# Two fetched tiles in 32 replaced by products with one-hot columns, in layers two and three of a graph network

## The chip, the core and the metric

One core of a Trainium2 chip runs the kernel. Its engines are TensorE (PE, with weight loads shown apart as PEld), VectorE (DVE), ScalarE (ACT), GpSimd (POOL) and SyncE (SP). The metric is the time on the device in microseconds (us), the median of several runs; lower is better.

## The reference

A graph of 12,500 nodes with 64 features and 212,500 edges, sorted by destination. Four layers follow one another, each on the normalised features `h`; layers two and three, the last two, are what the change touches:

```python
neigh = segment_sum(feat[edge_src], edge_dst, num_segments=N_NODES)      # layer two
h = (1.0 + eps[0]) * feat + neigh
h = maximum(h @ W1 + b1, 0.0) @ W2 + b2
...
agg = segment_sum(x[src], dst, num_segments=N_NODES)                     # layer three
mean = agg / maximum(cnt, 1.0)[:, None]
out = relu(mean @ W_l.T + b_l + x @ W_r.T)
```

In both, the row of each edge's source is looked up and the rows are summed by destination.

## The kernel before, in words

Edges are cut into tiles of 128 (P), eight tiles (K) make a step, four steps (RING) make a turn. A layer has 208 steps, 52 turns (TURNS). `edge_sums` (L1680) does both layers; its loops are written for each engine and run beside one another, tied by semaphores.

- GpSimd (`gather_rows`, L1272): for each step `s = 4 i + r` it waits until the step four before is summed (`seg_done`) and the indices are in (`idx_in[r]`), then issues one indirect DMA for each tile (L1280), which reads 128 rows of the table in HBM into `rows_of[:, r, k, :]`.
- SyncE (`load_indices`, L1263): loads the next turn's indices of slot `r` as soon as that slot's rows have landed.
- VectorE: for each step it subtracts the step's window base from the destinations (`rel`, L1751), compares with a row of numbers kept in PSUM (`hot`, L1718, one-hot columns for a window of 80 nodes), and adds the step's sums to the accumulator in SBUF (L1762). A step whose destinations reach past the window does further rounds (L1763). In layer two it adds the node's own features once a turn (`add_own`, L1726).
- TensorE: for each step it waits for the one-hot columns and the landed rows, then sums eight tiles with f32 products (L1835); once a turn it transposes two blocks of nodes (L1808), in layer three it also multiplies them (L1815).
- ScalarE copies these blocks (L1782, L1792).

`hold` is a wait followed by an increment of a semaphore that nobody waits for. `first_loop_last` and `first_then_loop` write the first turn (and the last) out and loop over the others. `h_nm` is the whole normalised table in SBUF in f32, 98 blocks (JU) of 128 nodes by 64 features; before, the layers read it from HBM.

The counting stage at the start (L431, L434, L558) makes bf16 one-hot columns on VectorE from two inputs in SBUF and multiplies them on TensorE; layer zero (L795 to L835) mixes f32 and bf16 products.

Of the kernel before, what the change touches and what calls it, by code (L numbers as in the profile page):

```python
# [5 lines left out]
ALU = mybir.AluOpType  # L6
# [6 lines left out]
P = 128  # L13
# [39 lines left out]
LANDED = 16 * K  # L53
LAST_TILES = -(-N_EDGES // P) - (SUPERS - 1) * K
# [34 lines left out]
def gnn_kernel(nc, x_in, src_steps, src_rows, src_cols, dst_cols, edge_t, w0bd, w1ab, w1c, w2x, wihx, whx,  # L89
               w21, b21, w22, b22, eps_in, wl3, wr3b, out):  # L90
    with ExitStack() as ctx:
# [1180 lines left out]
        def gather_rows(pool, layer, table, dest, landed, used):  # L1272

            for i in first_loop_last(pool, TURNS):
                for r in range(RING):
# [3 lines left out]
                    for k in range(tiles_of(s)):  # L1279
                        pool.indirect_dma_start(  # L1280
# [399 lines left out]
        def edge_sums(layer, table):  # L1680

            with ExitStack() as ph:
                rows_of = sb(ph, f"h_rows{layer}", [P, RING, K, F])
                rel = sb(ph, f"rel{layer}", [P, K])
                hot = sb(ph, f"hot{layer}", [P, 2, K, W])
# [8 lines left out]
                if layer == 3:  # L1694
# [4 lines left out]
                                                 "own_kept"))  # L1699
                landed = [sem(f"l{layer}_landed{r}") for r in range(RING)]  # L1700
# [3 lines left out]
                with nc.Block() as block:  # L1704
                    @block.sync
                    def _(sp):
                        load_indices(sp, landed)

                    @block.gpsimd
                    def _(pool):  # L1710
                        pool.wait_ge(table_stored, 16 * CHUNKS * layer)
                        gather_rows(pool, layer, table, rows_of, landed, seg_done)

                    @block.vector
                    def _(dve):
                        def one_hots(b, offsets):

                            return dve.tensor_tensor(hot[:, b, :, :], ps_iota[:, 0:1, 0:W].to_broadcast([P, K, W]),  # L1718
                                                     offsets[:, :, None].to_broadcast([P, K, W]), ALU.is_equal)
# [19 lines left out]

                        if layer == 3:  # L1740
                            dve.memset(h_pair_t[F:F + 1, :], 1.0).then_inc(ones_set, 1)
                        dve.memset(acc_t[:, :], 0.0).then_inc(cleared, 1)
                        dve.wait_ge(iota_set, 1)
                        dve.wait_ge(cleared, 1)
                        for i in first_then_loop(dve, TURNS):
                            for r in range(RING):
                                s = RING * i + r
                                b = r % 2
                                base, more = window_parts_of(s, dve)
                                hold(dve, hot_ready, s)  # L1750
                                dve.tensor_scalar(rel[:, :], dstf[:, bass.ds(s * K, K)], base_all[:, bass.ds(s, 1)],  # L1751
                                                  None, ALU.subtract).then_inc(rel_ready, 1)

                                hold(dve, seg_done, s - 1)
                                hold(dve, rel_ready, s + 1)
                                one_hots(b, rel).then_inc(hot_ready, 1)
# [6 lines left out]
                                with dve.If(more > 0):  # L1763
# [3 lines left out]
                                    with dve.Fori(0, more) as w:  # L1767
                                        dve.tensor_scalar(rel[:, :], rel[:, :], -float(W), None, ALU.add)
                                        dve.drain()
                                        one_hots(b, rel).then_inc(segx_hot, 1)  # L1770
# [3 lines left out]
                                        dve.drain()  # L1774

                    if layer == 2:
                        @block.scalar
                        def _(act):

                            for i in first_then_loop(act, TURNS):  # L1780
# [4 lines left out]
                    if layer == 3:  # L1785
                        @block.scalar
                        def _(act):

                            for i in first_then_loop(act, TURNS):
# [13 lines left out]
                    def _(pe):  # L1803
# [6 lines left out]

                        def own_terms(i):
# [9 lines left out]
                        for i in first_loop_last(pe, TURNS):  # L1821
                            for r in range(RING):
# [7 lines left out]
                                more = word % PACK  # L1830
                                pe.wait_ge(hot_ready, s + 1)
                                need(pe, acc_done, s - 1)
                                pe.wait_ge(landed[r], LANDED * i + 16 * tiles_of(s))
                                for k in range(K):
                                    last = pe.matmul(ps_seg[0:F, b, 0, 0:W], rows_of[:, r, k, :], hot[:, b, k, :],  # L1835
# [226 lines left out]
```

## Time and profile before

| what | value |
|---|---|
| median of 3 runs | 9300.19 us (9296.57 to 9307.69) |
| the profiled execution | 9287.68 us |
| its span | 9285.9 us |
| busy share of the span | PE 53%, PEld 49%, DVE 39%, ACT 18%, POOL 71% |
| mean granted TensorE clock | 0.562 of 2.4 GHz |

Busy time is what an engine spent in instructions; the bracket behind a row is the idle time just before it and what ended it ("issue": nothing that the profile shows). The granted clock 0.50 is 1.2 GHz, 1.00 is 2.4 GHz. Layer two runs from about 5010 to 7082 us of the span, layer three from about 7160 to 9245.

### The profile page before, as it was taken

The page shows a single profiled execution, that of the slowest core. Times are in us where ns is not written, and L with a number is a line of the kernel's source. Part 1 is how long each engine was busy: PE and PEld are TensorE (multiplying, and loading weights), DVE is VectorE, ACT ScalarE, POOL GpSimd, SP SyncE. Part 2 cuts the span into 40 slices and gives each one's busy share as a digit, 9 for nine tenths or more (in the row PEclk, how much of TensorE's full clock was granted, in tenths as well). Part 3 has the DMA queues.
Part 4 walks back from the last instruction along what each step waited for, and adds up shares of the span by engine and source line. Part 5 has one row for each costly group of instructions (what it writes and reads, how often), then busy time and mean ns, then how long its engine had stood idle before and what let it go on. Part 6 is the DMA issues. An engine that isn't in the chain of part 4 may idle for free. (4 is left out here: it accounts for less than half of the span.)

```text
span 9285.9 us, 146205 instructions
## 1 busy us (share of the span) xinstructions
PE 4939.3 (53%) x31445; PEld 4522.1 (49%) x31446; DVE 3637.8 (39%) x7396; ACT 1679.1 (18%) x4855; POOL 6573.0 (71%) x6906
## 2 busy tenths in 40 slices
PE   6888888888676767667665222222223222222223
PEld 5777777777566666666664222222223222222223
DVE  9888888888654333333334111111113111111112
ACT  4455555555540000000002000000001000000000
POOL 3677777777427777777775777777774777777777
PEclk6666666666775555555556555555556555555555
DMA  8122222222552222222211111111111111111111
GB/s 330 53 55 54 55 54 55 54 55 54 169 155 51 44 43 43 43 44 43 43 40 27 27 27 27 27 27 27 27 27 32 27 27 27 27 27 27 27 27 37
DMA packets 529193, 478.54 MB, mean 52 GB/s; under 512 B 366106, under 2 KB 370348, under 8 KB 526813
## 3 DMA queue, kind: packets, MB, share of 16 engines
q0 software_dynamic: 212608, 218.99, 11.3%
q1 hardware_dynamic: 314328, 254.96, 9.7%
q14 instruction: 295, 2.41, 0.1%
q10 hardware_dynamic: 1925, 1.58, 0.1%
q8 instruction: 37, 0.61, 0.0%
HBM read 332.70 MB, written 142.29 MB: 51 GB/s over the span
## 5 line engine op out<-in xcount | busy, mean ns | idle before, releaser
L1280 POOL DMA_INDIRECT h_rows<-h_tab,idx x3322 | 3134.0, 943 | 1115.2 <-issue 1011.8
L1835 PE MATMUL ps_seg<-hot,h_rows 128*64 128x80 f32 x6656 | 987.1, 343 | 3022.5 <-DMA h_rows<-h_tab,idx 2949.0
L1835 PEld LDWEIGHTS ps_seg<-hot,h_rows 128*64 128x64 f32 x6656 | 896.1, 227 | 3132.8 <-issue 2281.3
L917 POOL DMA_INDIRECT sorted_tab<-msg,row_at x1661 | 1590.4, 957 | 663.2 <-issue 499.6
L1280 POOL DMA_INDIRECT a_rows<-a_tab,idx x1661 | 1567.2, 944 | 533.8 <-issue 505.7
L1762 DVE TENSOR_TENSOR acc_t<-acc_t,ps_seg 64x80 f32 x416 | 95.6, 230 | 3025.7 <-PE ps_seg L1835 3025.7
L807 PE MATMUL ps_at<-next_at,lo_t 128*128 128x98 f32 x3328 | 1035.9, 408 | 326.7 <-ACT next_at L870 260.8
L807 PEld LDWEIGHTS ps_at<-next_at,lo_t 128*128 128x128 f32 x3328 | 762.4, 283 | 378.0 <-issue 212.3
L835 PE MATMUL ps_msg<-u_win,hot_t 128*128 128x64 f32 x3328 | 832.7, 346 | 7.5 <-DVE hot_t L740 7.5
L1451 PE MATMUL ps_seg<-hot,act_rows 128*65 128x80 f32 x3328 | 492.2, 342 | 544.7 <-ACT act_rows L1524 544.7
L835 PEld LDWEIGHTS ps_msg<-u_win,hot_t 128*128 128x128 f32 x3328 | 768.4, 284 | 12.2 <-DVE hot_t L740 11.6
L1484 PE MATMUL ps_pre<-ends_w,ends_of 113*128 113x64 f32 x3328 | 727.2, 410 | 66.8 <-DVE ends_of L1394 66.8
L1484 PEld LDWEIGHTS ps_pre<-ends_w,ends_of 113*128 113x128 f32 x3328 | 709.9, 323 | 78.6 <-DVE ends_of L1394 76.9
L1451 PEld LDWEIGHTS ps_seg<-hot,act_rows 128*65 128x65 f32 x3328 | 448.9, 229 | 591.8 <-issue 591.8
L870 ACT ACTIVATE next_at<-ps_next 128x98 f32<-128x98 f32 x1665 | 419.3, 252 | 912.3 <-PE ps_next L795 834.3
L1429 DVE TENSOR_TENSOR pre<-ps_pre,a_rows 128x512 f32<-128x512 f32 x208 | 143.7, 691 | 869.7 <-DMA a_rows<-a_tab,idx 837.4
L1524 ACT ACTIVATE act_rows<-pre 128x512 f32<-128x512 f32 x208 | 130.9, 629 | 1950.9 <-DVE pre L1429 1950.9
L713 DVE SCALAR_TENSOR_TENSOR dup<-lo_row,lo_f,ps_const 128x128 bf16<-128x128 bf16 x1664 | 446.3, 340 | 0.3 <-DMA lo_row<-lo_tab 0.3
L795 PE MATMUL ps_next<-one_hi,one_lo 128*128 128x98 bf16 x1664 | 422.8, 254 | 22.2 <-ACT next_at L870 8.1
L813 PE MATMUL ps_at<-one_hi,dup 128*128 128x98 bf16 x1664 | 429.0, 258 | 0.0
L1782 ACT ACTIVATE h_pair<-h_nm 128x128 f32 (+1 forms) x52 | 16.1, 309 | 2003.2 <-PE ps_pair L1808 1999.8
L1718 DVE TENSOR_TENSOR hot<-ps_iota,rel 128x640 f32<-128x640 f32 x416 | 342.9, 824 | 68.5 <-DVE rel L1751 19.7
(227 smaller groups left out, 7259.4 us busy)
## 6 DMA issues: line engine op xcount, KB each, us to landing
sorted_tab<-acc_t SPq DMA_DIRECT2D x16, 4030.0 KB
landed_rows<-sorted_tab SPq DMA_DIRECT2D x124, 520.0 KB
lo_row<-lo_tab SPq DMA_DIRECT2D x209, 256.0 KB
h_rows<-h_tab,idx POOLq DMA_INDIRECT x3322
ends_of<-edge_t SPq DMA_DIRECT2D x208, 132.0 KB
sorted_tab<-msg,row_at POOLq DMA_INDIRECT x1661
a_rows<-a_tab,idx POOLq DMA_INDIRECT x1661
idx<-src_steps SPq DMA_DIRECT2D x624, 4.0 KB, 1.7
```

Source lines behind the costliest of these rows:

```text
L713: dve.scalar_tensor_tensor(out=dup[:, b, k, :], in0=lo_row[:, b, k * P:(k + 1) * P], scalar=lo_f[:, bass.ds(s * K + k, 1)], in1=ps_const[: ...
L795: pe.matmul(ps_next[:, 0:JU], one_lo[:, b, k, :], one_hi[:, b, k, :], start=False, stop=False, skip_group_check=True).then_inc(next_added, 1)
L807: pe.matmul(ps_at[:, h, q, 0:JU], lo_t[:, b, k, :], next_at[:, k % 2, :], start=True, stop=False, skip_group_check=True)
L813: pe.matmul(ps_at[:, h, q, 0:JU], dup[:, b, k, :], one_hi[:, b, k, :], start=False, stop=True, skip_group_check=True).then_inc(at_done, 1)
L835: last = pe.matmul(ps_msg[:, b, k, :], hot_t[:, b, k, :], u_win[:, r, :], start=(k == 0), stop=(k == K - 1), skip_group_check=True)
L870: nc.scalar.activation(next_at[:, k % 2, :], ps_next[:, 0:JU], ACT.Copy).then_inc(next_kept, 1)
L917: pool.indirect_dma_start(sorted_tab[:, :], bass.IndirectOffsetOnAxis(ap=row_at[:, r, k:k + 1], axis=0), msg[:, r, k, :], None).then_inc(s ...
L1280: pool.indirect_dma_start(dest[:, r, k, :], None, table[:, :], bass.IndirectOffsetOnAxis(ap=idx[:, r, k:k + 1], axis=0)).then_inc(landed[r ...
L1451: last = pe.matmul(ps_seg[0:F + 1, b, 0, 0:W], act_rows[:, b, k, :], hot[:, b, k, :], start=(k == 0), stop=(k == K - 1))
L1484: last = pe.matmul(ps_pre[:, b, k, :], ends_of[:, r, k, :], ends_w[:, r, :], start=(k == 0), stop=False, skip_group_check=True)
L1718: return dve.tensor_tensor(hot[:, b, :, :], ps_iota[:, 0:1, 0:W].to_broadcast([P, K, W]), offsets[:, :, None].to_broadcast([P, K, W]), ALU ...
L1835: last = pe.matmul(ps_seg[0:F, b, 0, 0:W], rows_of[:, r, k, :], hot[:, b, k, :], start=(k == 0), stop=(k == K - 1))
```

## The change

In each turn but the first, tiles 6 and 7 of step `r = 2` (FOUND = 2, FOUND_K = 6, FOUND_R = 2) are not fetched. Their rows are found one turn ahead. The table is split once in each layer into three bf16 parts that add up to the f32 value (`h_parts`: ScalarE makes the high part, VectorE the two others). For each of the two tiles TensorE multiplies 98 one-hot matrices (128 nodes by 128 edges) with the 98 blocks of 192 columns and accumulates in PSUM; VectorE adds the three parts into the place where the fetched rows would have landed. The 98 matrices come in 7 blocks of 14 (FOUND_PARTS, FOUND_W), so 14 blocks a turn: four in each of steps 0 to 2, two in step 3. In the first turn seven lie in each of steps 2 and 3, the last turn finds nothing. The step's one-hot columns `hot` are made a step ahead and have four buffers in place of two.

```diff
-        def load_indices(sp, landed):
-            with sp.Fori(1, TURNS) as i:
+        def load_indices(sp, landed, load_codes):
+            load_codes(1)
+            for i in first_loop_last(sp, TURNS):
...
+                    load_codes(i + 1)
                 for r in range(RING):
                     s = RING * i + r
-                    hold(sp, landed[r], LANDED * i)
+                    hold(sp, landed[r], (LANDED - 16 * FOUND) * i + 16 * FOUND if r == FOUND_R else LANDED * i)
...
                     for k in range(tiles_of(s)):
+                        if (r, k) in found and not (isinstance(i, int) and i == 0):
+                            continue
                         pool.indirect_dma_start(
...
-                rel = sb(ph, f"rel{layer}", [P, K])
-                hot = sb(ph, f"hot{layer}", [P, 2, K, W])
+                rel = sb(ph, f"rel{layer}", [P, RING, K])
+                hot = sb(ph, f"hot{layer}", [P, RING, K, W])
...
+                window_of = sb(ph, f"window_of{layer}", [P, FOUND, P], BF16)
+                window_no = sb(ph, f"window_no{layer}", [P, JU, 2], BF16)
+                node_hot = sb(ph, f"node_hot{layer}", [P, 2, FOUND_W, P], BF16)
+                h_parts = sb(ph, f"h_parts{layer}", [P, JU, 3 * F], BF16)
+                ps_found = psum(ph, f"ps_found{layer}", [P, FOUND, 512])
...
+                def split_in(i, r):
+                    return (2 * r, 2 * r + 1) if isinstance(i, int) and i == 0 and r < 2 else ()
+                def found_in(i, r):
+                    every = [(n, c) for n in range(FOUND) for c in range(FOUND_PARTS)]
+                    if isinstance(i, int) and i == TURNS - 1:
+                        return ()
+                    if isinstance(i, int) and i == 0:
+                        return every[FOUND_PARTS * (r - 2):FOUND_PARTS * (r - 1)] if r >= 2 else ()
+                    return every[4 * r:4 * r + 4]
+                def high_parts(act):
+                    for g in range(4):
+                        nc.scalar.activation(h_parts[:, js, 0:F], h_nm[:, js, :], ACT.Copy).then_inc(parts_high, 1)
...
+                        def load_codes(i):
+                            hold(sp, codes_placed, i - 1)
+                            sp.dma_start(codes_i[:, 0, :], codes_of[at, FOUND_K * P:(FOUND_K + FOUND) * P].to_broadcast([P, FOUND * P])
+                                         ).then_inc(codes_in, 16)
...
+                        def split_parts(g):
+                            dve.wait_ge(parts_high, g + 1)
+                            dve.tensor_tensor(mid, h_nm[:, js, :], high, ALU.subtract).then_inc(parts_step, 1)
+                            dve.tensor_tensor(rest, h_nm[:, js, :], high, ALU.subtract).then_inc(parts_step, 1)
+                            dve.wait_ge(parts_step, 3 * g + 2)
+                            dve.tensor_tensor(low, rest, mid, ALU.subtract).then_inc(parts_step, 1)
+                        def place_codes(i):
+                            hold(dve, codes_in, 16 * i + 16)
+                            hold(dve, nodes_ready, FOUND * FOUND_PARTS * i)
+                            dve.tensor_scalar(codes_i[:, 1, :], codes_i[:, 0, :], P - 1, None, ALU.bitwise_and).then_inc(codes_step, 1)
+                            dve.tensor_scalar(codes_i[:, 2, :], codes_i[:, 0, :], 7, None, ALU.arith_shift_right).then_inc(codes_step, 1)
+                            hold(dve, codes_step, 5 * i + 2)
+                            dve.tensor_copy(codes_f[:, 0:2, :], codes_i[:, 1:3, :]).then_inc(codes_step, 1)
+                            hold(dve, codes_step, 5 * i + 3)
+                            dve.tensor_scalar(codes_f[:, 2, :], codes_f[:, 0, :], pidx[:, 0:1], None, ALU.is_equal).then_inc(codes_step, 1)
+                            hold(dve, codes_step, 5 * i + 4)
+                            dve.scalar_tensor_tensor(out=window_of.rearrange("p n e -> p (n e)"), in0=codes_f[:, 1, :], scalar=1.0,
+                                                     in1=codes_f[:, 2, :], op0=ALU.add, op1=ALU.mult).then_inc(codes_step, 1)
+                            hold(dve, codes_step, 5 * i + 5)
+                            dve.sem_inc(codes_placed, 1)
+                        def node_columns(i, n, c):
+                            at = FOUND * FOUND_PARTS * i + FOUND_PARTS * n + c
+                            hold(dve, nodes_used, at - 1 if n or c else at)
+                            dve.tensor_tensor(node_hot[:, (FOUND_PARTS * n + c) % 2, :, :].rearrange("p w (e k) -> p w e k", k=2),
+                                window_no[:, c * FOUND_W:(c + 1) * FOUND_W, None, :].to_broadcast([P, FOUND_W, P // 2, 2]),
+                                window_of[:, n, :].rearrange("p (e k) -> p e k", k=2)[:, None, :, :]
+                                .to_broadcast([P, FOUND_W, P // 2, 2]), ALU.is_equal).then_inc(nodes_ready, 1)
+                        def hot_columns(r, s):
+                            dve.tensor_scalar(rel[:, r, :], dstf[:, bass.ds(s * K, K)], base_all[:, bass.ds(s, 1)],
+                                              None, ALU.subtract).then_inc(rel_ready, 1)
+                            hold(dve, seg_done, s - RING + 1)
+                            hold(dve, rel_ready, s + 1)
+                            one_hots(r).then_inc(hot_ready, 1)
...
+                        hot_columns(0, 0)
+                        for i in first_loop_last(dve, TURNS):
                             for r in range(RING):
                                 s = RING * i + r
                                 b = r % 2
+                                for g in split_in(i, r):
+                                    split_parts(g)
+                                for n, c in found_in(i, r):
+                                    if n == 0 and c == 0:
+                                        place_codes(i)
+                                    node_columns(i, n, c)
                                 base, more = window_parts_of(s, dve)
-                                hold(dve, hot_ready, s)
-                                dve.tensor_scalar(rel[:, :], dstf[:, bass.ds(s * K, K)], base_all[:, bass.ds(s, 1)],
-                                                  None, ALU.subtract).then_inc(rel_ready, 1)
-                                hold(dve, seg_done, s - 1)
-                                hold(dve, rel_ready, s + 1)
-                                one_hots(b, rel).then_inc(hot_ready, 1)
+                                hold(dve, hot_ready, s + 1)
+                                if not (isinstance(s, int) and s == SUPERS - 1):
+                                    hot_columns((r + 1) % RING, s + 1)
                                 if layer == 2 and r == 3:
                                     add_own(i)
...
+                                if (FOUND - 1, FOUND_PARTS - 1) in found_in(i, r):
+                                    hold(dve, found_done, FOUND * i + FOUND)
+                                    hold(dve, seg_done, RING * i + FOUND_R + 1)
+                                    for n in range(FOUND):
+                                        dve.tensor_reduce(rows_of[:, FOUND_R, FOUND_K + n, :],
+                                                          ps_found[:, n, 0:3 * F].rearrange("p (c f) -> p f c", c=3), AX_X,
+                                                          ALU.add).then_inc(found_kept, 1)
...
+                        def find_rows(i, n, c):
+                            at = FOUND * FOUND_PARTS * i + FOUND_PARTS * n + c
+                            hold(pe, nodes_ready, at + 1)
+                            if c == 0:
+                                hold(pe, found_kept, FOUND * i)
+                            for w in range(FOUND_W):
+                                j = c * FOUND_W + w
+                                last = pe.matmul(ps_found[:, n, 0:3 * F], node_hot[:, (FOUND_PARTS * n + c) % 2, w, :],
+                                                 h_parts[:, j, :], start=(j == 0), stop=(j == JU - 1))
+                            last.then_inc(nodes_used, 1)
...
+                                for n, c in found_in(i, r):
+                                    find_rows(i, n, c)
                                 pe.wait_ge(hot_ready, s + 1)
                                 need(pe, acc_done, s - 1)
-                                pe.wait_ge(landed[r], LANDED * i + 16 * tiles_of(s))
+                                if r == FOUND_R:
+                                    hold(pe, found_kept, FOUND * i)
+                                    pe.wait_ge(landed[r], (LANDED - 16 * FOUND) * i + LANDED)
+                                else:
+                                    pe.wait_ge(landed[r], LANDED * i + 16 * tiles_of(s))
```

## Rows read from the trace of the kernel before

**Rows 1.** Groups by line, shapes apart: name, shapes, count | busy us, mean ns | idle.

```profile
L1280 POOL DMA_INDIRECT h_rows<-h_tab,idx x3322 | 3134.0, 943 | 1115.2 <-issue 1011.8 <-DMA h_tab<-h_nm 103.4
...
L726 DVE TENSOR_REDUCE at_f<-picked 128x4 f32<-128x392 f32 x416 | 233.5, 561 | 60.8
...
L729 DVE CAST row_at<-at_f 128x4 int32<-128x4 f32 x416 | 82.0, 197 | 60.8
...
L204 DVE TENSOR_TENSOR h_nm<-x_nm,st 128x1792 f32<-128x1792 f32 x1 | 2.0, 2024 | 0.0
```

**Rows 2.** Stretches, in layer two: us, busy us of PE, PEld, DVE, ACT, POOL, clock, DMA.

```profile
5100.00:6000.00 900.00, 227.76 (x1488) 198.29 (x1489) 129.14 (x314) 7.11 (x23) 680.26 (x722) 0.50 0.15 27
```

**Rows 3.** Timeline of one step, layer two: start, duration, engine, line, names, idle before.

```profile
6008.40 0.94 POOL L1280 DMA_INDIRECT h_rows<-h_tab,idx  x1 [0.30 <-issue]
...
6009.69 2.37 PE L1835 MATMUL ps_seg<-hot,h_rows 128*64 128x80 f32 x16 [7.55 <-DMA h_rows<-h_tab,idx]
...
6012.36 0.23 DVE L1762 TENSOR_TENSOR acc_t<-acc_t,ps_seg 64x80 f32 x1 [6.89 <-PE ps_seg L1835]
...
6014.02 0.30 DVE L1751 TENSOR_SCALAR rel<-dstf,base_all 128x8 f32 x1 [1.43 <-issue]
```

**Rows 4.** Timeline of the counting stage, TensorE's bursts and VectorE's one-hot columns.

```profile
91.63 0.92 PE L558 MATMUL ps_deg<-one_hi,one_lo 128*128 128x98 bf16 x16 [0.56 <-DVE one_hi L434]
93.65 0.91 PE L558 MATMUL ps_deg<-one_hi,one_lo 128*128 128x98 bf16 x16 [1.11 <-DVE one_hi L434]
...
97.69 1.39 PE L558 MATMUL ps_deg<-one_hi,one_lo 128*128 128x98 bf16 x16 [1.12 <-DVE one_hi L434]
...
101.51 1.22 DVE L431 TENSOR_TENSOR one_lo<-iota_k,src_lo 128x2048 bf16<-128x2048 bf16 x1
102.64 0.97 DVE L434 TENSOR_TENSOR one_hi<-iota_k,hi_b 128x1568 bf16<-128x1568 bf16 x1
...
103.76 1.47 PE L558 MATMUL ps_deg<-one_hi,one_lo 128*128 128x98 bf16 x16 [0.56 <-DVE one_hi L434]
```

**Rows 5.** Stretches where the clock changes, columns as in rows 2.

```profile
94.00:98.00 4.00, 1.77 (x34) 1.52 (x32) 4.00 (x5) 4.00 (x36) 4.00 (x1) 0.98 0.92 389
...
300.00:2400.00 2100.00, 1751.20 (x11372) 1634.27 (x11371) 1702.99 (x3850) 1093.51 (x3050) 1557.40 (x1627) 0.65 0.21 54
...
1517.00:1518.00 1.00, 1.00 (x9) 1.00 (x8) 1.00 (x5) 0.00 (x0) 0.70 (x2) 0.60 0.11 33
...
1520.00:1521.00 1.00, 0.31 (x3) 0.10 (x1) 0.87 (x2) 0.49 (x3) 0.90 (x1) 1.00 0.74 168
1521.00:1522.00 1.00, 0.21 (x1) 0.21 (x2) 1.00 (x2) 1.00 (x3) 0.80 (x1) 0.61 0.49 149
...
2496.00:2500.00 4.00, 1.96 (x16) 1.69 (x16) 2.61 (x6) 1.94 (x8) 1.45 (x2) 1.00 0.77 257
```

**Rows 6.** Timeline in layer one: VectorE's addition, its next operation, and a fetch.

```profile
2906.74 0.23 DVE L1365 TENSOR_TENSOR acc_t<-acc_t,ps_seg 65x80 f32 x1 [1.37 <-PE ps_seg L1451]
2907.57 0.46 DVE L1355 TENSOR_SCALAR rel<-dstf,base_all 128x8 f32 x1 [0.59 <-issue]
...
2907.09 0.94 POOL L1280 DMA_INDIRECT a_rows<-a_tab,idx  x1 [0.30 <-issue]
```

**Rows 7.** Timeline: GpSimd's operations beside VectorE's with two inputs in SBUF.

```profile
75.39 74.44 POOL L357 CAST acc_t<-acc_t 104x2048 bf16<-104x2048 int32 x1 [58.82 <-DVE acc_t L463]
...
147.99 0.15 DVE L468 TENSOR_SCALAR eps<-eps 128x1 f32<-128x1 f32 x1
...
4968.31 2.43 DVE L219 SCALAR_TENSOR_TENSOR h_nm<-h_nm,st 128x2048 f32<-128x2048 f32 x1
...
4968.67 2.65 POOL L1638 TENSOR_TENSOR mix<-mix,new 128x256 f32<-128x256 f32 x1
...
4973.45 0.72 POOL L1638 TENSOR_TENSOR mix<-mix,new 128x256 f32<-128x256 f32 x1
```

More of the change, by code:

```diff
@@ L53 @@
 LANDED = 16 * K
+FOUND = 2
+FOUND_R, FOUND_K = 2, K - FOUND
+FOUND_PARTS = 7
+FOUND_W = JU // FOUND_PARTS
 LAST_TILES = -(-N_EDGES // P) - (SUPERS - 1) * K
@@ L1706, in _ @@
                     def _(sp):
-                        load_indices(sp, landed)
+                        codes_of = src_rows.rearrange("c h e -> (c h) e")
+                        def load_codes(i):
+                            hold(sp, codes_placed, i - 1)
+                            at = bass.ds(nc.s_assert_within(RING * i + FOUND_R, 0, SUPERS - 1,
+                                                            skip_runtime_bounds_check_because="turns end with the last step")
+                                         if not isinstance(i, int) else RING * i + FOUND_R, 1)
+                            sp.dma_start(codes_i[:, 0, :], codes_of[at, FOUND_K * P:(FOUND_K + FOUND) * P].to_broadcast([P, FOUND * P])
+                                         ).then_inc(codes_in, 16)
+                        load_indices(sp, landed, load_codes)
                     @block.gpsimd
@@ L1711, in _, with one_hots @@
                         pool.wait_ge(table_stored, 16 * CHUNKS * layer)
-                        gather_rows(pool, layer, table, rows_of, landed, seg_done)
+                        gather_rows(pool, layer, table, rows_of, landed, seg_done, [(FOUND_R, FOUND_K + n) for n in range(FOUND)])
                     @block.vector
                     def _(dve):
-                        def one_hots(b, offsets):
-                            return dve.tensor_tensor(hot[:, b, :, :], ps_iota[:, 0:1, 0:W].to_broadcast([P, K, W]),
-                                                     offsets[:, :, None].to_broadcast([P, K, W]), ALU.is_equal)
+                        def one_hots(r):
+                            return dve.tensor_tensor(hot[:, r, :, :], ps_iota[:, 0:1, 0:W].to_broadcast([P, K, W]),
+                                                     rel[:, r, :, None].to_broadcast([P, K, W]), ALU.is_equal)
@@ new lines, in split_parts @@
+                        def split_parts(g):
+                            js = slice(part_bounds[g], part_bounds[g + 1])
+                            rest = h_rest[:, 0:js.stop - js.start, :]
+                            high, mid, low = (h_parts[:, js, c * F:(c + 1) * F] for c in range(3))
+                            dve.wait_ge(parts_high, g + 1)
+                            need(dve, parts_step, 3 * g)
+                            dve.tensor_tensor(mid, h_nm[:, js, :], high, ALU.subtract).then_inc(parts_step, 1)
+                            dve.tensor_tensor(rest, h_nm[:, js, :], high, ALU.subtract).then_inc(parts_step, 1)
+                            dve.wait_ge(parts_step, 3 * g + 2)
+                            dve.tensor_tensor(low, rest, mid, ALU.subtract).then_inc(parts_step, 1)
@@ L1742, in _ @@
                         dve.memset(acc_t[:, :], 0.0).then_inc(cleared, 1)
-                        dve.wait_ge(iota_set, 1)
+                        dve.wait_ge(iota_set, 2)
                         dve.wait_ge(cleared, 1)
-                        for i in first_then_loop(dve, TURNS):
+                        hot_columns(0, 0)
+                        for i in first_loop_last(dve, TURNS):
                             for r in range(RING):
@@ L1842, in _ @@
                                         for k in range(K):
-                                            last = pe.matmul(ps_seg[0:F, b, 0, 0:W], rows_of[:, r, k, :], hot[:, b, k, :],
+                                            last = pe.matmul(ps_seg[0:F, b, 0, 0:W], rows_of[:, r, k, :], hot[:, r, k, :],
                                                              start=(k == 0), stop=(k == K - 1))
```

36 lines of the change are left out of this document (32 added, 4 removed).

## The prediction

> **What bounds the kernel now.** I began with the groups by line [rows 1]. The fetches of layers two and three are GpSimd's costliest group: 3322 of them, 943 ns each, with 1115.2 us idle before them, of which 103.4 us is the start of the two layers. The reader is to see a period: 0.943 + (1115.2 - 103.4)/3320 = 1.248 us a fetch, 32 x 1.248 = 39.9 us a turn, and 52 turns make each layer 2.08 ms. Next, busy time by stretch [rows 2]: in 900 us of layer two GpSimd is at work for 680, TensorE for 228 at the granted clock 0.50 (1.2 GHz, the lower of its two levels), VectorE for 129. Last, the timeline of one step [rows 3]: TensorE's sums take 2.37 us and stood idle 7.55 us before them, released by a landing. So in these layers GpSimd sets the time, 102 of the 104 turns are touched, and TensorE has about 29 us of a turn to spare, VectorE 34.
>
> **What is removed.** From turn 1 on, step r = 2 of each turn issues six fetches instead of eight: 2 x 51 x 2 = 204 fetches. At 1.248 us that is 254.6 us, or 2.50 us a turn, provided that GpSimd still sets the pace, which would then be 30 x 1.248 = 37.4 us.
>
> **What is added on TensorE.** Per turn 2 x 98 = 196 products of 192 bf16 columns, in 14 blocks of 14. The bursts of the counting stage are of that kind [rows 4]: 16 products of 98 columns took 1.47 us. They fit one column a cycle: 1.31 us at 1.2 GHz, and 0.16 of tail. At the high level 16 took 0.91: 0.65 of columns, the tail, and some 6 ns a product. So 192 columns cost 160 ns low and 86 ns high, a block 2.24 or 1.20 us, the turn's 14 blocks 31.4 or 16.8 us. The sums stay: 4 x 2.37 = 9.5 us low, taken as half that high.
>
> **What is added on VectorE.** A block's columns are 1792 elements. The rows have 2048 in 1.22 us and 1568 in 0.97 [rows 4], so 1.09 us, 15.3 us a turn. With two buffers a block's columns wait for the block but one before, so at the high level each pair costs 1.20 + 0.16 + 0.15 + 1.09 + 0.15 = 2.75 us (0.15 us is VectorE's end to TensorE's start in those rows). The first two blocks of a step don't wait, so I take 1.3 us a block, 18.2 us a turn.
>
> **The gap between steps.** VectorE makes the next step's columns only after it has added the last sums. From the end of the sums: 0.30 us to the addition and 0.23 for it [rows 3], the branch, 1.09 for the first columns, 0.15 to TensorE. The branch with its waits is 0.59 us in layer one [rows 6]; where a window is read as well and the loop turns it is 1.43 [rows 3]. The new columns stand ahead of that reading, so I take 0.5, near the first. That is 2.27 us. Before r = 0 come the loop (0.4), two reductions of 192 elements (392 take 561 ns, so 0.35 each) and the five steps on the codes, each waiting for the one before. Those last: from 1.2 us (five at the 197 ns of the smallest row) to 3.3 (five at 561 and five waits of 0.1), I take 2.2, since 256 and 512 elements lie between [rows 1]. So 5.6 us, and 3 x 2.27 + 5.6 = 12.4 us a turn in which TensorE has no blocks.
>
> **TensorE's turn.** At the low level throughout 12.4 + 31.4 + 9.5 = 53.3 us; at the high 12.4 + 18.2 + 4.8 = 35.4, under GpSimd's 37.4. So the granted clock decides. With a share h of the working time high, the 40.9 us of low work take 40.9/(1 + 0.78 h). GpSimd's 37.4 is reached at h = 0.82, today's 39.9 at 0.62. The rows bound h [rows 5]: in layer zero, with TensorE busy 83%, the clock averages 0.65, so 30% high; each step ends with it idle, the clock falls there (0.61 in the microsecond with 0.21 busy), and rises only about 6 us into the next dense stretch. Against that, the counting stage held the high level from 91.6 to about 98 us with bursts of 0.91 us and 1.11 us of idleness [rows 4], and at 2496 us it is 1.00 with TensorE busy 1.96 of 4 us. The new blocks are the counting stage's kind, unbroken for 5 to 9 us, then a 2.27 us gap. I take one fall a turn, at the 5.6 us gap, and a second in every third turn; at some 5 us until it rises that is 7 us of 26 low, h = 0.73. Then 40.9/1.57 = 26.1, and the turn is 38.5 us: 1.4 us shorter, 147 us over 102 turns.
>
> **The rest.** The first turn fetches all rows. VectorE's twelve subtractions of about 1568 elements (1792 take 2024 ns [rows 1], so 1.8 us, 21 us a layer) lie in its first two steps, behind 40 us of fetches that wait for nobody. Its 14 blocks fall into two steps, near 13 us each, where fetches need 10, and these delay the ring: 8 us a layer, between none and 20. ScalarE's four copies, taken at the same 1.8 us, lie there too, beside VectorE's. The one-hot columns, made a step ahead now (0.82 us, and the offsets before them), cost nothing: they were covered by the 7.55 us idle before, and now lie beside the blocks; if blocks run high they are still shorter than the last block and sums. SyncE issues one more load a turn ahead of its four index loads; it waits for codes placed a turn earlier, so the index loads behind it, and GpSimd behind those, are not held unless VectorE lags a whole turn. Transposes and own terms run inside the gap.
>
> **Sum.** 147 - 16 = 131 us off the profiled execution's 9287.7 us, 9157; the median of the runs shown stands 12.5 us above that execution, so 9170.
>
> **Rivals.** *GpSimd sets the pace throughout*, the best end of my case: 254.6 us off, 9045.
> *The clock falls at every gap.* Then h is layer zero's 0.3, T = 33.1, the turn 45.5: 5.6 x 102, 9870. Halfway, h = 0.55, it is 41.0 and 9410. It decides from h under 0.62. For it: layer zero's gap is shorter than mine and the clock fell in each step [rows 5]. Against: that stage mixes f32 products with weight loads. The Trainium skill (TensorE: Matmul & The Clock Gate, HAM oscillation) has such a kernel, thin multiplications that wait between bursts and lose the clock each time; by that rule the 9870 would come out. The clock that held through the counting stage's idleness speaks against it here.
> *VectorE keeps GpSimd from its port.* Both inputs of the new columns lie in SBUF; in these layers the kernel before pairs its larger operations with PSUM. The rows show the price of two SBUF inputs [rows 7]: GpSimd's conversion at L357 lasted 74.4 us and ended as VectorE's run of one-hot columns broke off at 147.99, and an addition that takes 0.72 us took 2.65, until VectorE's 2.43 us operation was over. A fetch also holds something: the small operation at 2907.57 took 0.46 us [rows 6], its like 0.30 [rows 3], and it ended with the fetch. If a fetch has to wait for such an operation, 15.3 us in 37 meet it 41% of the time for 0.55 us on average, 6.7 us a turn: 44.1 us, 9730. A wait of 0.1 us a fetch already gives 40.4 and 9350; it decides from 0.08. No row has a fetch beside an operation of this kind. Between nothing and 9730 I take nothing, as 943 ns a fetch [rows 1] is the time beside everything that VectorE does now. The Trainium skill (SBUF — State Buffer, Who interferes with whom) lets an operation with two SBUF inputs block GpSimd's reads, while the making of descriptors needs the write side (inferred there); by it the outcome hangs on how a fetch reads its indices, which no row shows.
> *Nothing to measure.* h near 0.62, or gains eaten by the first turns; or the fetches aren't left out, which the diff's condition excludes but for turn 0.
>
> **Chances.** About 0.2% is what a measurement here can tell from no change. My case, with its best end, 0.46: its own range is 9045 to 9280. Clock falls 0.22, port 0.22, nothing 0.10. So faster 0.46, same 0.10, slower 0.44. The range reaches from 9045 to 9560: it takes in my case, no change, and a little over half of the two slower ones; their upper ends, some 0.2, are left out.
>
> **What would show it.** Right: fetches 204 fewer, still 943 ns at 0.30 us distance; the new products near 160 or 86 ns; the granted clock of layers two and three at 0.8 or above; before r = 0 a gap near 5.6 us, elsewhere 2.3. Wrong: fetches over 1.0 us long beside the new columns (the port); a clock near 0.65 with GpSimd waiting for the sums (falls); gaps over 3 us, which raise the turn by the same amount.

## The result and the profile after

The changed kernel takes 9402.34 us (median of 6 runs, 9398.13 to 9405.88) beside 9298.38 for the kernel before (6 runs, 9292.63 to 9307.69): a ratio of 1.0111, 95% interval 1.0098 to 1.0124. It is slower by 104 us. Its profiled execution took 9390.27 us, 102.6 more than that of before.

The groups by line of the changed kernel (columns as in [rows 1]):

```profile
L1291 POOL DMA_INDIRECT h_rows<-h_tab,idx x3118 | 3295.8, 1057 | 1055.3 <-issue 931.3
L1938 PE MATMUL ps_found<-h_parts,node_hot 128*128 128x192 bf16 x19992 | 2180.7, 277 | 1226.5 <-DVE node_hot L1810 1153.1
...
L1810 DVE TENSOR_TENSOR node_hot<-window_no,window_of 128x1792 bf16<-128x1792 bf16 x1428 | 1524.4, 1091 | 617.3 <-PE ps_found L1938 482.3
...
L1975 PE MATMUL ps_seg<-hot,h_rows 128*64 128x80 f32 x6656 | 568.3, 241 | 199.8 <-DVE hot L1772 80.8
```

There are 204 fetches fewer, but one lasts 1057 ns in place of the 943 of [rows 1]. These two terms make up the result: 204 x 1.248 = 254.6 us saved, 3118 x 0.114 = 355 us lost, +101 of the 102.6. GpSimd's idle time before the fetches is 0.34 us each with the layers' starts (105.8 us) in it, nearly all of the rest "issue". For TensorE it waits 18.3 us in 60 waits of 0.30 us, which is its usual distance, so it waits for nobody, and what stretches is the fetch itself.

The stretch of layer two that answers to [rows 2]:

```profile
5100.00:6000.00 900.00, 599.70 (x5812) 536.77 (x5813) 505.67 (x776) 6.81 (x22) 698.26 (x663) 0.84 0.15 28
```

GpSimd is at work for 698 us in 663 operations, where before it was 680 in 722; TensorE went from 228 to 600 us and its granted clock from 0.50 to 0.84.

The timeline of a turn in layer two, GpSimd and VectorE (start, duration, engine, line, names, idle before):

```profile
6003.08 2.09 DVE L1810 TENSOR_TENSOR node_hot<-window_no,window_of 128x1792 bf16<-128x1792 bf16 x2 [0.29 <-issue]
6003.15 1.84 POOL L1291 DMA_INDIRECT h_rows<-h_tab,idx  x1 [0.31 <-issue]
...
6005.29 0.94 POOL L1291 DMA_INDIRECT h_rows<-h_tab,idx  x1 [0.30 <-issue]
...
6012.73 0.43 DVE L1796 CAST codes_f<-codes_i 128x512 f32<-128x512 int32 x1
6012.78 1.20 POOL L1291 DMA_INDIRECT h_rows<-h_tab,idx  x1 [0.30 <-issue]
...
6018.77 1.09 DVE L1810 TENSOR_TENSOR node_hot<-window_no,window_of 128x1792 bf16<-128x1792 bf16 x1 [1.94 <-PE ps_found L1938]
...
6019.44 1.24 POOL L1291 DMA_INDIRECT h_rows<-h_tab,idx  x1 [0.30 <-issue]
```

Add up the ends. The single operation runs until 6019.86, the fetch until 6020.68: 0.82 us later. The first of the pair ends at 6003.08 + 1.09 = 6004.17, the fetch at 6004.99: again 0.82, and the second of the pair, which runs until 6005.17, does not hold it. The conversion ends at 6013.16, the fetch at 6013.98. A fetch of 0.94 us thus seems to need something some 0.12 us after its start; if VectorE holds it, the fetch waits to the end of that one operation, and the other 0.82 us then run beside whatever comes. I set all 3118 fetches against VectorE's rows in this way (the first of a pair taken as 1.09 us long). Of the 748 fetches over 0.99 us, 716 end 0.82 us, to 0.02, after an operation of L1810; these are together 335 us longer than undisturbed ones. The rest fall to the split of the table and the steps on the codes. Counted the other way round: 627 fetches started 0.1 to 0.9 us after a single operation of L1810 or the first of a pair had started, and all 627 were held. The conversion at 6012.73 has one input only and holds a fetch too (1.20 us), so two inputs in SBUF are not the whole condition.

### The profile page after: what moved, and what is told of

Read it like the earlier page. It is cut to its first block and busy times, and to the rows that moved or that the text cites. A ratio compares the mean times of both kernels' runs of the same rounds, so it can differ in the third digit from the quotient of the medians.

```text
span 9388.5 us, 196890 instructions
## 1 busy us (share of the span) xinstructions
PE 6639.6 (71%) x51437; PEld 6072.3 (65%) x51438; DVE 5419.1 (58%) x9564; ACT 1688.8 (18%) x4863; POOL 6734.5 (72%) x6702
## 5 line engine op out<-in xcount | busy, mean ns | idle before, releaser
L1291 POOL DMA_INDIRECT h_rows<-h_tab,idx x3118 | 3295.8, 1057 | 1055.3 <-issue 931.3
L1938 PE MATMUL ps_found<-h_parts,node_hot 128*128 128x192 bf16 x19992 | 2180.7, 277 | 1226.5 <-DVE node_hot L1810 1153.1
L1938 PEld LDWEIGHTS ps_found<-h_parts,node_hot 128*128 128x128 bf16 x19992 | 1961.0, 111 | 1419.8 <-issue 1361.1
L1810 DVE TENSOR_TENSOR node_hot<-window_no,window_of 128x1792 bf16<-128x1792 bf16 x1428 | 1524.4, 1091 | 617.3 <-PE ps_found L1938 482.3
L1975 PE MATMUL ps_seg<-hot,h_rows 128*64 128x80 f32 x6656 | 568.3, 241 | 199.8 <-DVE hot L1772 80.8
L1975 PEld LDWEIGHTS ps_seg<-hot,h_rows 128*64 128x64 f32 x6656 | 503.1, 141 | 280.5 <-issue 188.3
```

The costliest lines, as they stand in the source:

```text
L1291: pool.indirect_dma_start(dest[:, r, k, :], None, table[:, :], bass.IndirectOffsetOnAxis(ap=idx[:, r, k:k + 1], axis=0)).then_inc(landed[r ...
L1810: dve.tensor_tensor(node_hot[:, (FOUND_PARTS * n + c) % 2, :, :].rearrange("p w (e k) -> p w e k", k=2), window_no[:, c * FOUND_W:(c + 1) ...
L1938: last = pe.matmul(ps_found[:, n, 0:3 * F], node_hot[:, (FOUND_PARTS * n + c) % 2, w, :], h_parts[:, j, :], start=(j == 0), stop=(j == JU ...
```

## Theories

**Port:** a fetch waits at its start for the end of a VectorE operation with two inputs in SBUF, and GpSimd sets the pace alone. **TensorE's turn:** the sums of r = 2 follow each other at 40.8 us (6000.83 to 6041.63, rows further down; 40.6 and 40.5 on the mean of turns 5 to 50 of the two layers), above the 39.9 of before; the blocks and gaps set the pace and the long fetches are of no account. **Both,** level with each other, 30 fetches of 1.057 + 0.30 us being 40.7 us a turn: in most turns neither GpSimd waits for sums nor TensorE for a landing, so the trace alone doesn't decide.

## Experiments

**1. One input in PSUM, same duration.** Half of each block's columns are written, with f32 numbers from PSUM; the rest of the buffer stays zero, so the found rows are incomplete.

```diff
-  node_hot[:, b, :, :] ..., window_no[:, c * FOUND_W:(c + 1) * FOUND_W, None, :] ..., window_of ...
+  node_hot[:, b, 0:FOUND_W // 2, :], ps_iota[:, 2, c * FOUND_W:c * FOUND_W + FOUND_W // 2, None] ..., window_of ...
```

> VectorE writes the columns of 7 of a block's 14 windows only (the other half of each buffer is set to zero once), with the window numbers read from PSUM: about 1.08 us an operation as before, but one SBUF input. TensorE multiplies as before, so its work and VectorE's pattern stay and the output is not the reference's. Port alone (a fetch waits for the end of an operation with two SBUF inputs, and only GpSimd sets the pace): fetches back at 943 ns, 355 us less, 9040. TensorE's turn alone (40.4 to 40.8 us by its sums, the long fetches beside it of no account): fetches at 943 ns too, but GpSimd then waits some 3 us a turn for sums, and the time stays within 20 us of 9400. Both at once, level with each other: 9360 to 9400, with GpSimd's waits.

Measured: 9324.98 us (10 runs), 1.0027 of the kernel before (1.0018 to 1.0037). Groups by line:

```profile
L1291 POOL DMA_INDIRECT h_rows<-h_tab,idx x3118 | 2963.3, 950 | 1347.9 <-issue 871.4 <-PEq L1988 370.4 <-DMA h_tab<-h_nm 106.1
...
L1810 DVE TENSOR_TENSOR node_hot<-ps_iota,window_of 128x896 bf16<-128x896 f32 x1428 | 1520.7, 1089 | 632.6 <-PE ps_found L1940 498.8 <-issue 89.5 <-DVE window_of L1801 35.6
```

The operation lasts as long (1089 ns), the fetch is back at 950. And now GpSimd waits 370 us for TensorE's queue, where it was 18 in the changed kernel. So the operation's length is not what holds the fetches; the edit also halves what is written and takes f32 numbers, and runs 5 and 11 part these from the place of the input. The hold isn't the only bound: with it gone the time falls by 77 us, not to the 9040 of the port alone. It ends 35 us under the window of both.

**2. Half the products.** TensorE multiplies 7 of a block's 14 matrices, so the found rows are incomplete; VectorE makes all.

```diff
-  for w in range(FOUND_W):
+  for w in range(FOUND_W // 2):
```

> TensorE leaves out 7 of the 14 products of each block (the found rows are then sums over half the nodes); VectorE's columns stay whole, with two SBUF inputs. TensorE's turn gets some 8 to 10 us shorter. Port alone: fetches still 1.03 to 1.09 us, 9370 to 9430. TensorE's turn alone: GpSimd is held by nothing more, 9050. Both level: 9370 to 9430, as the port still holds the fetches.

Measured: 9431.48 us, at the window's edge, ratio 1.0144 (1.0127 to 1.0161). Groups by line:

```profile
L1291 POOL DMA_INDIRECT h_rows<-h_tab,idx x3118 | 3326.7, 1067 | 1054.3 <-issue 938.6 <-DMA h_tab<-h_nm 104.8 <-PEq L1986 11.0
...
L1975 PE MATMUL ps_seg<-hot,h_rows 128*64 128x80 f32 x6656 | 773.9, 291 | 598.9 <-DMA h_rows<-h_tab,idx 515.6 <-DVE hot L1772 82.7
```

TensorE now waits 516 us for landings, and nothing is won (29 us are lost): the port alone is enough for the slowdown. TensorE's turn as the only cause is out.

**3. Both edits.** 

> Both edits: half the columns with one input in PSUM, half the products. All theories: fetches at 943 ns, no waits, 30 x 1.248 = 37.4 us a turn, 9040 to 9060. If it stays above 9100, something else than the port and TensorE's turn holds the layers.

Measured: 9077.74 us, ratio 0.9761 (0.9745 to 0.9777). Groups by line:

```profile
L1291 POOL DMA_INDIRECT h_rows<-h_tab,idx x3118 | 2979.8, 956 | 1055.0 <-issue 942.8 <-DMA h_tab<-h_nm 104.9 <-PEq L1988 7.0
```

Fetches of 956 ns, GpSimd held 7.0 us by TensorE: no third bound lies clearly above 37.4 us a turn. It misses the window by 18 us: 13 ns more than the 943 of [rows 1] are 40 us over 3118 fetches, which the expectation had left out.

**4. Codes early.** All work stays; the five steps on the codes move out of the gap before r = 0.

```diff
-                                    if n == 0 and c == 0:
-                                        if isinstance(i, int):
-                                            dve.wait_ge(parts_step, 12)
-                                        place_codes(i)
+                                    if n == 0 and c == 0 and isinstance(i, int):
...
+                                if r == 3 and not (isinstance(i, int) and i == TURNS - 1):
+                                    place_codes(i + 1)
```

> The five steps on the codes of the next turn move from the gap before r = 0 to step r = 3, where VectorE waits for the sums; all work stays. The gap of 6.1 us falls to about 3 us, so TensorE's turn gets 3 us shorter, more if the clock no longer falls there. Port alone: GpSimd's pace does not depend on it, 9370 to 9420, TensorE now waits for landings. TensorE's turn alone: 9390 - 101 x 3 = 9090. Both level: 9370 to 9420.

Measured: 9426.14 us, ratio 1.0136 (1.0119 to 1.0153). Groups by line:

```profile
L1290 POOL DMA_INDIRECT h_rows<-h_tab,idx x3118 | 3334.4, 1069 | 1053.4 <-issue 942.2
...
L1975 PE MATMUL ps_seg<-hot,h_rows 128*64 128x80 f32 x6656 | 624.5, 254 | 454.2 <-DMA h_rows<-h_tab,idx 368.5
```

The gap got shorter, and TensorE spends the gain on waiting for landings (368.5 us against 67.2). Nothing is won again, and a little is lost: the operations hold about as many fetches (some 720 in both runs), but each for longer (0.50 us beside 0.47 on average).

**5. Window numbers in PSUM, all work kept.** The pairs of bf16 are copied to PSUM once in each layer.

```diff
+  number = ps_no[:, 0:JU].bitcast(BF16).rearrange("p (j k) -> p j k", k=2)
...
+  dve.tensor_copy(ps_no[:, 0:JU], window_no.rearrange("p j k -> p (j k)").bitcast(F32) ...
...
-  window_no[:, c * FOUND_W:(c + 1) * FOUND_W, None, :]
+  number[:, c * FOUND_W:(c + 1) * FOUND_W, None, :]
```

> All work kept; the window numbers, the first input of the node columns, are copied to PSUM once a layer as pairs of bf16, so that each operation has one SBUF input. If it keeps its 1.09 us: the port theory gives fetches near 950 ns and, with TensorE's turn as the next bound, the time of the run with half the columns, 9310 to 9340, GpSimd waiting for TensorE. If the operation falls to an element a cycle (about 2.0 us): VectorE paces the blocks, 14 x 0.9 more, above 9900, with fetches at 950 ns all the same. If the port is not held by the second SBUF input but by the output or the operation's length: fetches stay near 1057 ns, 9400.

Measured: 9360.11 us, ratio 1.0071 (1.0054 to 1.0088). Groups by line:

```profile
L1291 POOL DMA_INDIRECT h_rows<-h_tab,idx x3118 | 2961.7, 950 | 1376.9 <-issue 869.6 <-PEq L1991 401.4 <-DMA h_tab<-h_nm 106.0
...
L1812 DVE TENSOR_TENSOR node_hot<-ps_no,window_of 128x1792 bf16<-128x1792 bf16 x1428 | 1520.3, 1088 | 648.0 <-PE ps_found L1943 515.1 <-issue 89.9 <-DVE window_of L1803 35.6
```

The full operation, with the same output, keeps its 1.09 us with one input in PSUM, and fetches go back to 950 ns. The time is TensorE's turn: GpSimd waits 401 us in 286 waits, of which 286 x 0.30 it would have spent anyway, so 3.1 us in each of 102 turns, 40.5 us with its own 37.4; the sums of r = 2 follow each other at 40.8 and 41.0 us on the mean of turns 5 to 50 of the two layers. It lies 20 us above the window and 35 above run 1. Most of that is TensorE's clock: 54 of a turn's 196 products run at the low level here and 51 in run 1's profiled execution, 160 ns from start to start in place of 82, and 3 x 0.078 x 102 = 24 us stand beside the 25 us between the two profiled executions. Why the clock is lower here stays open.

**6. Both bounds eased, all work kept** (edits 4 and 5). 

> Window numbers in PSUM and the steps on the codes in step r = 3: both bounds eased, all work kept. Two bounds in level: TensorE's turn 40.0 - 3.3 = 36.7 us or less, under GpSimd's 37.4, so 9080 to 9130, faster than the kernel before by 2%; fetches near 955 ns. If TensorE's clock gives the 3 us back, or a third bound stands close behind: 9200 to 9330.

Measured: 9061.74 us (9057.86 to 9063.93), ratio 0.9751 (0.9735 to 0.9767): 2.5% faster than the kernel before, 18 us under the window, and the best version here. Groups by line, then the timeline:

```profile
L1290 POOL DMA_INDIRECT h_rows<-h_tab,idx x3118 | 2968.0, 952 | 1054.9 <-issue 898.2 <-DMA h_tab<-h_nm 105.6 <-PEq L1991 50.9
...
L1811 DVE TENSOR_TENSOR node_hot<-ps_no,window_of 128x1792 bf16<-128x1792 bf16 x1428 | 1520.6, 1088 | 557.3 <-PE ps_found L1943 447.6 <-issue 90.9 <-DVE window_of L1802 0.5
```

```profile
5999.67 2.09 DVE L1811 TENSOR_TENSOR node_hot<-ps_no,window_of 128x1792 bf16<-128x1792 bf16 x2 [0.28 <-issue]
5999.98 0.95 POOL L1290 DMA_INDIRECT h_rows<-h_tab,idx  x1 [0.30 <-issue]
...
6008.17 2.09 DVE L1811 TENSOR_TENSOR node_hot<-ps_no,window_of 128x1792 bf16<-128x1792 bf16 x2 [0.32 <-issue]
6008.72 0.95 POOL L1290 DMA_INDIRECT h_rows<-h_tab,idx  x1 [0.30 <-issue]
```

The same meeting as before, 0.3 and 0.55 us into an operation, and the fetch takes 0.95. Of some 1,140 fetches whose point at 0.12 us falls into such an operation, none lasts over 0.99 us.

Runs 4 to 6 with the change itself make a square, in us (the kernel before took 9293 to 9298 beside them):

| | codes in the gap | codes early |
|---|---|---|
| both inputs in SBUF | 9402 | 9426 |
| one input in PSUM | 9360 | 9062 |

Neither edit alone beats the kernel before; together they take 340 us off. That is the mark of two bounds in level.

**7. Shorter operations** (both inputs in SBUF, codes early): blocks of 7 windows in four buffers.

```diff
-FOUND_PARTS = 7
+FOUND_PARTS = 14
...
-                node_hot = sb(ph, f"node_hot{layer}", [P, 2, FOUND_W, P], BF16)
+                node_hot = sb(ph, f"node_hot{layer}", [P, 4, FOUND_W, P], BF16)
...
-                    return every[4 * r:4 * r + 4]
+                    return every[8 * r:8 * r + 8]
```

> Both inputs in SBUF as in the change, codes early, but a block of 7 windows: 28 operations of about 0.6 us a turn in four buffers. Port, with a fetch held until the end of the one operation that runs: the stretch of a turn falls from 3.4 us to 28/14 x (0.6/1.09)^2 = 0.6 of it, 2.0 us, so 102 x 1.4 less than the run with codes early: 9280, if TensorE's turn stays under 39.5. If what counts is VectorE's busy share alone (16.8 us a turn in place of 15.3): fetches at 1.07 to 1.08 us, 9430.

Measured: 9347.05 us, ratio 1.0058 (1.0041 to 1.0075). Groups by line:

```profile
L1290 POOL DMA_INDIRECT h_rows<-h_tab,idx x3118 | 3249.1, 1042 | 1052.7 <-issue 942.4 <-DMA h_tab<-h_nm 103.4 <-PEq L1986 6.4
...
L1809 DVE TENSOR_TENSOR node_hot<-window_no,window_of 128x896 bf16<-128x896 bf16 x2856 | 1615.0, 621 | 284.7 <-PE ps_found L1938 188.7 <-issue 91.4 <-DVE window_of L1800 0.5
```

VectorE is busy longer, and the fetches got shorter (1042 for 1069): the busy share is not what counts. The fall beside run 4 is smaller than expected, 79 us and not 143: 894 fetches were held for 0.31 us on average, half an operation, 2.7 us a turn and not 2.0.

**8 and 9. One tile in 32** (FOUND = 1, seven blocks in steps 2 and 3), once as in the change, once with edits 4 and 5.

> The change with one tile in 32 in place of two: 31 fetches a turn, 7 blocks (four in step 2, three in step 3), both inputs in SBUF. TensorE's turn is some 9 us shorter than the change's, so it can't set the pace. Port: half the operations stretch the fetches by half of 3.2 us, against 1.25 saved: a turn of 39.94 - 1.25 + 1.6 = 40.3, with some 10 us a layer in the first turn 9340 to 9370, slower than before still. If TensorE's turn was what made the change slow: 38.7 us a turn and 9180.

> One tile, window numbers in PSUM, codes early. GpSimd's pace alone: 31 x 1.248 us, 102 x 1.248 = 127 us less than the kernel before, some 12 us for the first turns: 9180. Fetches at 950 ns, 3220 of them, no waits for TensorE.

Measured: 9390.81 us, ratio 1.0099 (1.0082 to 1.0116), fetches of 1014 ns, TensorE waiting 1356 us for landings; and 9196.83 us, ratio 0.9887 (0.987 to 0.9903), fetches of 951 ns. With TensorE far from the bound, seven operations still cost more than one saved fetch gives; it came out 21 us above its window, the PSUM version 17 above the expected 9180. With PSUM one tile saves 105 us and two save 231 (run 6), each beside its own kernel before.

**10 and 11. The port by itself.** The kernel before with 14 unused operations a turn of the same kind; nothing else is added to the turns.

```diff
+  dve.tensor_tensor(unused[:, at_of[0] % 2, :, :] ..., numbers[:, :, None, :] ..., places ..., ALU.is_equal)
```

> The kernel before, all fetches and nothing on TensorE, with 14 operations a turn on VectorE of the node columns' kind and size (1792 elements of bf16, both inputs in SBUF) whose output nobody reads, 4, 4, 4 and 2 in its wait for the sums. Port: a run of four back to back holds the first fetch that meets it 0.5 us on average and the third operation holds the next one 0.84 us, a run of two 0.5 only, 4 to 5 us a turn: 9720 to 9820, fetches near 1.08 us. If the added columns are harmless beside fetches: 9290 to 9310.

> The same unused operations with the first input in PSUM. Port held by the second SBUF input: fetches at 943 ns and 9290 to 9310. If an operation's length or its output holds the fetches: as the run with both inputs in SBUF, above 9700.

Measured (one run each, beside 9302.03 for the kernel before): 9770.64 and 9313.7 us. Groups by line and timelines, SBUF first, then PSUM:

```profile
L1280 POOL DMA_INDIRECT h_rows<-h_tab,idx x3322 | 3619.7, 1090 | 1114.6 <-issue 1011.8
```

```profile
6001.01 4.09 DVE L1756 TENSOR_TENSOR unused<-numbers,places 128x1792 bf16<-128x1792 bf16 x4
6001.58 1.34 POOL L1280 DMA_INDIRECT h_rows<-h_tab,idx  x1 [0.30 <-issue]
6003.22 1.69 POOL L1280 DMA_INDIRECT h_rows<-h_tab,idx  x1 [0.30 <-issue]
6005.22 0.94 POOL L1280 DMA_INDIRECT h_rows<-h_tab,idx  x1 [0.30 <-issue]
```

```profile
L1280 POOL DMA_INDIRECT h_rows<-h_tab,idx x3322 | 3142.3, 946 | 1114.9 <-issue 1012.3
```

```profile
6005.63 4.08 DVE L1759 TENSOR_TENSOR unused<-ps_no,places 128x1792 bf16<-128x1792 bf16 x4
6006.73 0.95 POOL L1280 DMA_INDIRECT h_rows<-h_tab,idx  x1 [0.31 <-issue]
6007.98 0.94 POOL L1280 DMA_INDIRECT h_rows<-h_tab,idx  x1 [0.30 <-issue]
```

In a run of four, the first fetch is held to the end of operation one, the next to the end of operation three (6001.01 + 2 x 1.00 + 1.08 = 6004.09, and 0.82 more is 6004.91, its end). So the hold needs neither the found rows nor TensorE; for this operation it is the second SBUF input. The mean fetch is 1090 ns with it and 946 without.

## Why the prediction was wrong

**The step that failed** is the value of the port: "Between nothing and 9730 I take nothing". Measured, the held fetches cost 3.3 us a turn. The reason given, that 943 ns is the time beside everything VectorE does now, held no evidence: the kernel before pairs its larger operations with PSUM, so its rows never had the two side by side, as the same paragraph said. The rival's linear estimate was near (0.1 us a fetch, 9350; measured 0.114 and 9402, with 40.9 us a turn for 30 fetches of 1.057 + 0.305). Fetches over 1.0 us long were also the sign of the port that the prediction had named. The rival's full price, 6.7 us a turn, was twice the 335/102 = 3.3 measured: after a hold the next fetch asks 0.82 + 0.30 + 0.12 = 1.24 us later, so the second of a pair (1.09 us) passes between two fetches.

The Trainium skill (SBUF — State Buffer, Who interferes with whom) lets an operation with two SBUF inputs block GpSimd's reads; runs 10 and 11 agree (1090 and 946 ns). It infers there that such an operation does not stall the making of descriptors, as that needs the write side; these fetches were held for up to the whole operation, and the measurement decides. That they are held some 0.12 us after their start, and not in the 0.82 after it, would fit the reading of the indices; no run moved the indices elsewhere, so this part is argued only. One of the rows that the prediction read for the port is looser than it says: the conversion at L357 ended at 75.39 + 74.44 = 149.83, 1.8 us after 147.99.

**TensorE's turn, the second miss.** Forecast 38.5 us; the rows give 40.8, and run 5 with the port out of the way 40.8 and 41.0. This alone would have made the change slower than the kernel before, too: run 5 took 9360. TensorE's timeline of the changed kernel, and two of its stretches (columns as in [rows 2]):

```profile
6000.83 1.32 PE L1975 MATMUL ps_seg<-hot,h_rows 128*64 128x80 f32 x16
6004.32 3.97 PE L1938 MATMUL ps_found<-h_parts,node_hot 128*128 128x192 bf16 x28 [2.17 <-DVE node_hot L1810]
6008.83 1.29 PE L1975 MATMUL ps_seg<-hot,h_rows 128*64 128x80 f32 x16 [0.54 <-PE ps_found L1938]
6016.22 7.63 PE L1938 MATMUL ps_found<-h_parts,node_hot 128*128 128x192 bf16 x56 [6.10 <-DVE node_hot L1810]
...
6027.16 2.47 PE L1938 MATMUL ps_found<-h_parts,node_hot 128*128 128x192 bf16 x28 [1.14 <-DVE node_hot L1810]
...
6036.52 2.47 PE L1938 MATMUL ps_found<-h_parts,node_hot 128*128 128x192 bf16 x28 [2.04 <-DVE node_hot L1810]
...
6041.63 1.32 PE L1975 MATMUL ps_seg<-hot,h_rows 128*64 128x80 f32 x16
```

```profile
6004.32:6008.29 3.97, 3.96 (x28) 3.37 (x28) 2.40 (x5) 0.00 (x0) 3.06 (x4) 0.59 0.12 21
...
6016.22:6023.85 7.63, 7.63 (x57) 6.99 (x58) 3.83 (x5) 0.00 (x0) 5.80 (x7) 0.61 0.20 40
```

- Gaps: 6.10 before r = 0 (forecast 5.6), 2.17, 2.04 and a third of 2.1 with the transposes in it (forecast 2.27); 12.4 us in sum, as forecast. (Five steps of 197 ns are 0.99 us and not the 1.2 of the prediction; the 2.2 that it took does not rest on it.)
- A product at the high level is 2.47/28 = 88 ns (forecast 86), the columns 1.09 us (1.09), the sums 1.32 (taken as half of 2.37).
- What was too small is the price of the low clock. 28 products take 2.47 us at the high level and took 3.97 behind the gap before r = 3; the 56 behind the longest gap took 7.63 and not 4.94. So the clock fell twice in this turn, 4.2 us, where I had 3.1 for one fall and a third. Over turns 5 to 50 of the two layers it fell 2.5 and 2.2 times a turn, and some 50 of the 196 products ran low, 3.9 us a turn. Blocks waiting for columns add 0.7 us to this turn and the sums 0.5. In my formula h is 0.56 and not 0.73 (0.65 from the clock's 4.2 us alone), nearly the rival's halfway case (41.0 us, 9410). That 9410 lies so near 9402 is in part luck, as run 5, with this turn and without the port, took 9360. The granted clock over the stretch is 0.84, as I asked of it: it averages over the gaps too, so it did not tell this.
- The Trainium skill (TensorE: Matmul & The Clock Gate, HAM oscillation) has the clock lost at each wait in a kernel that waits some 3 to 5 us for transfers between its bursts. For long gaps this trace agrees: from 5150 us of the span on, the clock fell in all 96 gaps of over 4 us that began at the high level. Three of a turn's four gaps are shorter than those waits, so the rival's 9870 did not follow from the page. In 147 gaps of 2.0 to 2.45 us the clock never fell; in the work behind them it fell 94 times and held 53 times (2.47 us for 28 behind a gap of 2.04).

**What held.** 204 fetches fewer at 1.248 us: with both bounds eased the gain is 231 us, and 9062 stands beside the forecast's best end of 9045. No fetch waits for its indices, though SyncE waits 1187 us in 100 waits for the codes; the one-hot columns a step ahead cost nothing (no wait of GpSimd in the groups above).

**First turns:** 8 us a layer for blocks that delay the ring. They cost about that, but by another way, so the size came out by luck. VectorE's subtractions hold the fetches (timeline, layer two):

```profile
5022.01 1.75 DVE L1782 TENSOR_TENSOR h_parts<-h_nm,h_parts 128x1536 bf16<-128x1536 f32 x1
5022.16 2.41 POOL L1291 DMA_INDIRECT h_rows<-h_tab,idx  x1 [0.30 <-issue]
...
5033.86 4.29 POOL L1291 DMA_INDIRECT h_rows<-h_tab,idx  x1 [0.30 <-issue]
...
5033.92 1.74 DVE L1782 TENSOR_TENSOR h_parts<-h_nm,h_parts 128x1536 bf16<-128x1536 f32 x1
5035.59 1.74 DVE L1783 TENSOR_TENSOR h_rest<-h_nm,h_parts 128x1536 f32<-128x1536 f32 x1
```

The 31 fetches until 5060 us are 11.8 us longer together than undisturbed ones, the first 32 of layer three 11.0. I had put the subtractions "behind 40 us of fetches that wait for nobody".

## What to carry to other kernels

Where GpSimd's indirect transfers set the pace, try one input of each larger VectorE operation with two in PSUM, as bf16 if both are bf16: here the operation cost the same (1.088 us beside 1.091) and the fetches kept their time (950 ns). A mean duration in a profile speaks only for the neighbours it had; ask which pairing the change brings that no row holds, and do not price it at nothing: here the kernel before with the new operations added, and nothing else changed, was enough to show that they cost (run 10). When two engines come out within a few per cent of each other in a sum, easing one may show little: try both together before calling either harmless.

## What was not expected of the hardware

- A fetch is held at one point only. It ends 0.82 us after the operation that held it (716 of 748), and an operation that starts later does not touch it. But one fetch of 4.29 us in each layer, above for layer two, was held through two subtractions in a row, whose rows overlap by 0.07 us; the pair at 6003.08 overlaps by 0.09 and let the fetch through. Why is open.
- An operation with one input can hold a fetch: in run 3, 34 fetches ended 0.82 us after the conversion of the codes (int32 to f32, 128x512), and were 0.25 us longer than undisturbed ones.
- The cost per operation depends on the spacing: 335/1428 = 0.23 us in pairs, 3322 x 0.147/1456 = 0.34 in runs of four (run 10), 279/2856 = 0.10 at 0.62 us each (run 7).
- 1792 bf16 elements with one input in PSUM took 1.088 us, 896 with f32 there 1.089. The Trainium skill (VectorE: DVE Perf Modes, Why PSUM operands drop a tier) caps an operation with a PSUM operand at two elements a cycle, and at one for f32; the two rows agree, as half the elements took as long.
